# Window attention of the third layer on 64x64 blocks of all tiles, and paired query slots in routed attention

**Profile.** One profiled execution on the slowest core, in us unless ns is written; L12 is line 12 of the kernel. 1 busy time (PEld: TensorE's weight loads), 2 busy tenths in 40 slices (PEclk: granted clock), 3 DMA queues, 4 the chain that ended last, 5 costly groups with the idle time before them and its releaser, 6 DMA issues. The chain is left out here.

```text
span 2659.3 us, 50920 instructions; the slowest of 8 cores (2625.4 to 2659.3 us)
## 1 busy us (share of the span) xinstructions
PE 2135.6 (80%) x17680; PEld 1388.8 (52%) x17680; DVE 1740.3 (65%) x4991; ACT 1592.6 (60%) x3575; POOL 781.8 (29%) x799
## 2 busy tenths in 40 slices
PE   5999957886499747849999999969374888888886
PEld 3655545555255535625555555647252556656655
DVE  3999926765499738936666666421344777777775
ACT  3999916775388615526777777523132666756664
POOL 1000025652100010023333333000105665756751
PEclk7999969998699957879999999979666999989997
DMA  3221111000100002474444443010003111111100
GB/s 103 72 73 58 57 60 30 18 22 7 61 18 17 12 21 89 127 162 109 100 97 102 99 101 70 1 64 1 20 2 98 44 36 47 51 35 46 27 20 9
DMA packets 97880, 145.38 MB, mean 55 GB/s; under 512 B 14237, under 2 KB 65226, under 8 KB 96426
## 3 DMA queue, kind: packets, MB, share of 16 engines
q1 hardware_dynamic: 97370, 141.58, 20.4%
q0 software_dynamic: 256, 0.52, 0.1%
HBM read 103.78 MB, written 24.71 MB: 48 GB/s over the span
## 5 line engine op out<-in xcount | busy, mean ns | idle before, releaser
L645 PE MATMUL l2a_att_ps<-l2a_att_kT,l2a_att_qT 128*128 128x512 f32 (+3 forms) x768 | 309.9, 513 | 38.6 <-DVE l2a_att_qT L768 28.6
L787 DVE CUSTOM_DVE_ANT_0 l2a_att_s<-l2a_att_ps,mask 128x128 f32<-128x128 f32 (+7 forms) x256 | 192.5, 752 | 103.1 <-PE l2a_att_ps L649 61.9
L731 ACT ACTIVATE l2a_att_s<-l2a_att_s,l2a_att_least 128x128 f32<-128x128 f32 (+7 forms) x256 | 195.8, 765 | 36.1 <-DVE l2a_att_least L787 36.1
L645 PEld LDWEIGHTS l2a_att_ps<-l2a_att_kT,l2a_att_qT 128*128 128x128 f32 x768 | 128.0, 194 | 122.8 <-issue 107.4
L737 ACT ACTIVATE l2a_att_pT<-l2a_att_ps 128x512 f32<-128x512 f32 (+1 forms) x192 | 93.2, 487 | 139.2 <-PE l2a_att_ps L663 139.1
L589 POOL TENSOR_TENSOR l2a_att_kT<-l2a_att_k_raw,l2a_att_k_code 128x512 f32<-128x512 f32 x32 | 37.0, 1157 | 443.4 <-PE l2a_att_ps L649 267.3
L1190 PE MATMUL l3f_layers_ps<-l3f_layers_wqkv,l3f_layers_hT 128*128 128x512 f32 x288 | 154.9, 665 | 13.9 <-DMA l3f_layers_wqkv<-in_L_ffn_Wqkv 13.9
L787 DVE CUSTOM_DVE_ANT_0 l0a_att_s<-l0a_att_ps,l0a_att_bias 128x1024 f32<-128x1024 f32 x128 | 155.3, 1215 | 11.9 <-DMA l0a_att_bias<-l0a_vec 11.5
L731 ACT ACTIVATE l0a_att_s<-l0a_att_s,l0a_att_least 128x1024 f32<-128x1024 f32 x128 | 148.5, 1160 | 17.1 <-DVE l0a_att_least L787 17.0
L811 DVE SCALAR_TENSOR_TENSOR l2a_att_s<-l2a_att_s,l2a_att_factor 128x128 f32<-128x128 f32 (+7 forms) x128 | 112.4, 878 | 63.6 <-ACT l2a_att_s L743 61.6
L663 PE MATMUL l0a_att_ps<-ident,l0a_att_s 128*128 128x128 f32 x1024 | 140.8, 281 | 9.1 <-DVE l0a_att_s L808 2.6
(11 more groups left out here) (532 smaller groups left out, 5712.1 us busy)
## 6 DMA issues: line engine op xcount, KB each, us to landing
l2a_att_q_raw<-l2a_q SPq DMA_DIRECT2D x32, 512.0 KB
l0a_att_bias<-l0a_vec SPq DMA_DIRECT2D x16, 960.0 KB
l3f_layers_wqkv<-in_L_ffn_Wqkv SPq DMA_DIRECT2D x6, 1536.0 KB, 8.9
l2a_q<-l2a_route_q_stage SPq DMA_DIRECT2D x8, 1024.0 KB, 5.3
l2a_k<-l2a_route_k_stage SPq DMA_DIRECT2D x8, 1024.0 KB, 5.3
l2a_att_k_raw<-l2a_k SPq DMA_DIRECT2D x16, 512.0 KB
l2a_att_k_raw<-l2a_k SPq DMA_DIRECT2D x32, 256.0 KB
l2a_att_k_code<-l2a_code SPq DMA_DIRECT2D x32, 256.0 KB
```

Source lines behind the costliest of these rows:

```text
L645: mm = pe.matmul(banks[:, j // BANK, 0:m], qT[b][:, at:at + P], kT[b][:, j:j + m], start=True, stop=(slots == 1))
L731: act.activation(x, x, ACT.Exp, bias=least[:, n % BUFS, slot:slot + 1], scale=-1.0, accum_out=total[:, n % BUFS, slot:slot + 1]).then_inc( ...
L787: dve.tensor_tensor_reduce(s[:, n % BUFS, slot, 0:n_keys], source, add, 1.0, 3.0e38, ALU.add, ALU.min, least[:, n % BUFS, slot:slot + 1]). ...
```

**Old kernel.**

| | us |
|---|---|
| time, median of 3 runs (2641.46 to 2760.42) | 2644.06 |
| time of the profiled execution | 2661.05 |
| its span, slowest core (the cores lie at 2625.4 to 2659.3) | 2659.3 |
| TensorE busy | 2135.6 (80%) |
| VectorE busy | 1740.3 (65%) |
| ScalarE busy | 1592.6 (60%) |
| GpSimd busy | 781.8 (29%) |
| first to last matmul of routed attention's scores, start times | 1175.3 and 1704.1 |
| first index load of the gather, start | 1888.76 |
| first matmul of the window attention, start | 1908.2 |
| last write of the window attention's output, start | 1986.8 |

**Reference program.**

```python
# L2: routed attention: 16 heads, 4 nodes, each query uses its top 2 nodes (its two "slots")
for n in range(K_NODES):
    p = pos[..., n]                               # position among the members of node n
    qr, kr = rotate(q, p), rotate(k, p)
    scores = einsum('bhid,bhjd->bhij', qr, kr) * SCALE
    scores = where(causal & member[n], scores, NEG)
    outs.append(softmax(scores) @ v)
y = (tk_w[..., None] * take_along_axis(stack(outs), tk_idx)).sum(axis=3)   # the two slots, weighted

# L3: windows of 64 rows that start every 32 rows; 16 heads of 8 elements
qkv = (x @ w_qkv + b_qkv)
idx = arange(nw)[:, None] * 32 + arange(64)[None, :]
scores = einsum('bhnqd,bhnkd->bhnqk', q[:, :, idx], k[:, :, idx]) / sqrt(8)
ow = einsum('bhnqk,bhnkd->bhnqd', softmax(scores), v[:, :, idx])
o = ow.reshape(b, nw * 64, c)[:, :l] @ w_out + b_out
```

**Modification.** Routed attention: a job with at most 512 keys is one unit for both slots, slot 0 in its first bank and slot 1 in its second; the node matmuls use row group 0 for the first and 32 for the second. A unit comes free when its last slot has been read. The third layer's gather and attention become one phase: the window rows are gathered first, into a tile of the phase, while weights load; all four tiles are turned, projected and evacuated together; scores are 64x64 blocks by four groups of four heads, in row and column tiles of TensorE; the mask goes away; a ones column in the values gives the sums; the loop over tiles has the scores of the next tile ahead of the turn of this one; ScalarE takes the copies of the turned blocks, and the division comes once at the end.

```diff
     def units(n):
         n_keys = keys(jobs[n % J][1])
-        return [(slot, n_keys) for slot in range(slots)]
+        if slots > 1 and n_keys <= BANK:
+            return [((0, 1), n_keys)]
+        return [((slot,), n_keys) for slot in range(slots)]
+    def of_slot(n, slot):
+        return slot % len(units(n))
+    def last_read(n, i):
+        return n * slots + (slots if len(units(n)) == 1 else i + 1)
...
-                for i, (slot, w) in enumerate(units(n)):
-                    if slot != part:
+                for i, (its, w) in enumerate(units(n)):
+                    if i != part:
                         continue
                     use = units_before[n] + i
                     if use >= UNITS:
-                        pe.wait_ge(unit_read, use - UNITS + 1)
+                        pe.wait_ge(unit_read, last_read(*unit_uses[use - UNITS]))
...
+                    chunks = [(slot * L + qt * P, j, min(BANK, w - j)) for slot in its for j in range(0, w, BANK)]
+                    for bank, (at, j, m) in enumerate(chunks):
+                        mm = pe.matmul(banks[:, bank, 0:m], qT[b][:, at:at + P], kT[b][:, j:j + m], start=True, stop=(slots == 1))
                     if slots > 1:
+                        for bank, (at, j, m) in enumerate(chunks):
+                            rows = slice(bank * ROW_TILE, bank * ROW_TILE + nodes)
+                            mm = pe.matmul(banks[:, bank, 0:m], q_node[b][rows, at:at + P], k_node[b][rows, j:j + m], start=False, stop=True)
                     mm.then_inc(scored, 1)
...
-def gather_phase(nc, S, name, x_rows, own_rows, window_rows, win_tok):
...
+        @block.gpsimd
+        def _(pool):
+            pool.memset(v[:, :, :, :, D:], 1.0)
+            pool.wait_ge(index_loaded, 32)
+            for i, (to, landed) in enumerate(((win_tok, windows), (S.x_tok, rows))):
                 for t in range(NTL):
+                    pool.indirect_dma_start(to[:, t, :], None, x_rows, ...).then_inc(landed, 16)
+            pool.drain().then_inc(v_ready, 1)
+            pool.wait_ge(rows, 16 * NTL)
...
+            for i in (1, 0):
+                pe.matmul(ps[:, 1 + i, :], w[:, i * E:(i + 1) * E], hT[:], start=True, stop=True).then_inc(projected, 1)
...
+            def scores(n):
+                pe.wait_ge(projections_read, 2)
                 pe.wait_ge(kh_ready, n + 1)
+                pe.wait_ge(scores_read, n)
+                for g in range(GROUPS):
+                    rows = slice(g * P // GROUPS, (g + 1) * P // GROUPS)
+                    for i in range(2):
+                        mm = pe.matmul(ps[i * W:(i + 1) * W, g, 0:IN_GROUP * W], q[rows, n * P + i * W:n * P + (i + 1) * W],
+                                       kh[rows, n, i, :, :].rearrange("p j n -> p (j n)"), start=True, stop=True)
+                mm.then_inc(scored, 1)
...
+            def product(n):
+                pe.wait_ge(v_ready, 2)
+                pe.wait_ge(pT_ready, 2 * n + 2)
+                for i in range(PAIRS):
+                    for odd in range(2):
+                        rows = slice(odd * W, (odd + 1) * W)
+                        for win in range(2):
+                            mm = pe.matmul(ps[win * W:(win + 1) * W, 6 + odd, (n * PAIRS + i) * (D + 1):(n * PAIRS + i + 1) * (D + 1)],
+                                           pT[rows, n % 2, i, win * W:(win + 1) * W], v[rows, n, win, 2 * i + odd, :], start=True, stop=True)
+                mm.then_inc(multiplied, 1)
+            scores(0)
+            for n in range(NTL):
+                if n + 1 < NTL:
+                    scores(n + 1)
+                turns(n)
+                product(n)
...
+            for n in range(NTL):
+                act.wait_ge(scores_read, n + 1)
+                act.activation(s[:, n % 2], s[:, n % 2], ACT.Exp, scale=-1.0).then_inc(p_ready, 1)
...
+                dve.tensor_reduce(low[:, n % 2, :].rearrange("p (g j) -> p g j", g=GROUPS), ps[:, 0:GROUPS, 0:IN_GROUP * W].rearrange("p g (j n) -> p g j n", n=W), AX, ALU.min)
                 dve.drain()
+                for g in range(GROUPS):
+                    mm = dve.tensor_tensor(s[:, n % 2, IN_GROUP * g:IN_GROUP * (g + 1), :], ps[:, g, 0:IN_GROUP * W].rearrange("p (j n) -> p j n", n=W),
+                                           bcast(low[:, n % 2, IN_GROUP * g:IN_GROUP * (g + 1)], 2, W), ALU.subtract)
+                mm.then_inc(scores_read, 1)
...
```

More of the change, by code:

```diff
@@ L443, in attention_phase @@
     units_before, turned_before = counter(lambda n: len(units(n))), counter(lambda n: len(quads(n)))
+    unit_uses = [(n, i) for n in range(LAST) for i in range(len(units(n)))]
     copied_before = [counter(lambda n: len(quads(n)) > i) for i in range(2)]
@@ L552, in _ @@
                         if pair:
-                            sp.wait_ge(unit_read, units_before[first_job(pair - 1, b) + NT])
+                            sp.wait_ge(unit_read, slots * (first_job(pair - 1, b) + NT))
                         row = bias_rows[h, :]
@@ L639, in scores @@
                     if use >= UNITS:
-                        pe.wait_ge(unit_read, use - UNITS + 1)
[L642 to L645, removed]
+                        pe.wait_ge(unit_read, last_read(*unit_uses[use - UNITS]))
+                    banks = unit_banks(use)
+                    chunks = [(slot * L + qt * P, j, min(BANK, w - j)) for slot in its for j in range(0, w, BANK)]
+                    for bank, (at, j, m) in enumerate(chunks):
+                        mm = pe.matmul(banks[:, bank, 0:m], qT[b][:, at:at + P], kT[b][:, j:j + m], start=True, stop=(slots == 1))
                     if slots > 1:
-                        for j, m in chunks:
-                            rows = slice(j // BANK * ROW_TILE, j // BANK * ROW_TILE + nodes)
-                            mm = pe.matmul(banks[:, j // BANK, 0:m], q_node[b][rows, at:at + P], k_node[b][rows, j:j + m], start=False, stop=True)
+                        for bank, (at, j, m) in enumerate(chunks):
+                            rows = slice(bank * ROW_TILE, bank * ROW_TILE + nodes)
+                            mm = pe.matmul(banks[:, bank, 0:m], q_node[b][rows, at:at + P], k_node[b][rows, j:j + m], start=False, stop=True)
                     mm.then_inc(scored, 1)
@@ L727, in exp @@
                 for slot in its:
-                    act.wait_ge(unit_read, units_before[n] + slot + 1)
+                    act.wait_ge(unit_read, n * slots + slot + 1)
                     x = s[:, n % BUFS, slot, 0:n_keys]
@@ L779, in lowest @@
                     dve.wait_ge(turned, turned_before[n - BUFS + 1])
[L780 to L788, removed]
+                use = units_before[n] + of_slot(n, part)
+                dve.wait_ge(scored, use + 1)
+                dve.sem_inc(entered, 1)
+                first = part * BANK if len(units(n)) < slots else 0
+                source = unit_banks(use).rearrange("p a n -> p (a n)")[:, first:first + n_keys]
+                dve.tensor_tensor_reduce(s[:, n % BUFS, part, 0:n_keys], source, add, 1.0, 3.0e38, ALU.add, ALU.min,
+                                         least[:, n % BUFS, part:part + 1]).then_inc(unit_read, 1)
             def factors(n):
@@ L2032, in _, with window_attention_phase @@
                 dve.drain()
-def gather_phase(nc, S, name, x_rows, own_rows, window_rows, win_tok):
+def window_attention_phase(nc, S, name, x_rows, own_rows, window_rows, w_qkv, b_cols, b_v, head_rows, O):
+    H, D, W = 16, 8, 64
+    TW = NTL * P
+    GROUPS, IN_GROUP, PAIRS = 4, 4, H // 2
+    scale = -1.0 / float(np.sqrt(D))
     with ExitStack() as ctx:
         sb, sem, ps = phase_tools(nc, ctx, name)
-        index = sb("index", [P, 2, NTL], I32)
-        loaded, gathered = sem("loaded"), sem("gathered")
+        index, win_tok = sb("index", [P, 2, NTL], I32), sb("win_tok", [P, NTL, E])
+        w, cols, nbq = sb("w", [P, 3 * E]), sb("cols", [P, 2]), sb("nbq", [P, 1])
+        bv = sb("bv", [P, E])
+        own, own_in_group = sb("own", [P, H]), sb("own_in_group", [P, IN_GROUP])
+        hT, q, k = sb("hT", [P, TW]), sb("q", [P, TW]), sb("k", [P, TW])
+        kh = sb("kh", [P, NTL, 2, IN_GROUP, W])
+        v = sb("v", [P, NTL, 2, H, D + 1])
+        s, pT = sb("s", [P, 2, H, W]), sb("pT", [P, 2, PAIRS, P])
+        low, inv = sb("low", [P, 2, H]), sb("inv", [P, 2, NTL, PAIRS])
+        index_loaded, windows, rows, loaded = sem("index_loaded"), sem("windows"), sem("rows"), sem("loaded")
+        h_turned, hT_ready, projected, projections_read = (sem(n) for n in ("h_turned", "hT_ready", "projected", "projections_read"))
+        groups_ready, kh_ready, v_ready, scored, scores_read = (sem(n) for n in ("groups_ready", "kh_ready", "v_ready", "scored", "scores_read"))
+        p_ready, turned, pT_ready, multiplied = (sem(n) for n in ("p_ready", "turned", "pT_ready", "multiplied"))
         block = ctx.enter_context(nc.Block())
@@ L2044, in _ @@
         def _(sp):
```

(141 more changed lines are left out.)

**Predicted.** The prediction took TensorE to bound routed attention, and the third layer's serial tiles to fill no engine. Savings on one core add: 2644 - 15 - 44 = 2585 us, range 2563 to 2610.

**Effect.** Faster: a run takes 3.3% less time than it did.

The changed kernel takes 2557.13 us, median of 4 runs (2550.53 to 2565.39). Against the kernel before the ratio is 0.9666, 95% interval 0.9645 to 0.9686: faster by 3.3%, some 88 us, where 59 were forecast.

A forecast was written before the change was run, and what follows sets the result against it.

The forecast's parts named there:

- 15 us forecast: Routed attention: second node matmuls of 64 short jobs hide behind the first, 0.23 us each on average, saving 15 us.
- "a little" of TensorE's idle time: Routed attention: deeper slot buffering for short jobs may return a little of TensorE's 5 idle us in a 240 us window.
- hiding: Routed attention, short jobs: back-to-back node matmuls on different row groups save 0.22 to 0.38 us less some 0.07, average 0.23.
- 44 us forecast: Gather and third-layer attention: about 99 us before, estimated at 55 us after the change, so 44 us less.
- five steps: Third layer: 11 us to the rows, 7 to first scores, 6 to first turn, four tiles of 7, 3 for the end.
- The term for the product matmuls of 64x64: Third layer: 64 product passes a tile take 2 to 4 us, from 224 such matmuls elsewhere at 34 ns each.
- The rival, VectorE starved: Routed attention: scoring both slots ahead starves VectorE, TensorE waits 1.5 us more per short job, 2696 us; slower given 0.02.

**Why the prediction was wrong.**

The prediction said faster, for the right two stretches and with the right places for the two savings, but it forecast 59 us (2585, range 2563 to 2610), and about 88 came (2557.13 us). The main cause of the outcome is the third layer's attention, whose stretch fell from 98.2 to 43.2 us (medians over the cores, index load to output), chiefly because its rows are projected and its keys spread once for all tiles, because its tiles overlap, and because its blocks are smaller. Routed attention, 538.8 to 500.4 us, is the second, and its term was the one that was mis-sized most.

**Routed attention: 15 us forecast, 38 measured.** The step that failed said that a job with at most 512 keys saves only the node matmul of its second slot (the bf16 matmul over four rows that adds the routing mask), which hides behind the first slot's, 0.23 us a job; besides that it expected no more than "a little" of TensorE's idle time. Three things were saved. Runs that took back one part each separate them; a head took 32.84 us before and 30.51 after:

| | a head, us | 16 heads, us |
|---|---|---|
| wait and buffering: both slots in one unit, but in the old order f32, node, f32, node (32.84 to 32.23) | 0.61 | 9.8 |
| fewer changes between f32 and node matmuls: order f32, f32, node, node, both node matmuls on one row group (32.23 to 31.04) | 1.19 | 19.0 |
| node matmuls beside each other on two row groups (31.04 to 30.51) | 0.53 | 8.5 |

These sum to 37.3 of the stage's 38.4 us; the rest lies in its start and end. The forecast term itself, hiding, was too large: 0.13 us a short job, not 0.23. The 0.22 to 0.38 us that a record of a node matmul shows is not what a second one beside it saves; that is its columns, 128 to 512 of them at 2.4 GHz (granted clock 1.00), which make up the 0.53 us. The largest term was not in the sum at all. With f32, node, f32, node inside one unit a 128-key job's scores took 1.05 us, with f32, f32, node, node 0.70, though the same matmuls ran (0.05 us of the difference is the second row group). TensorE lost about 0.15 us on average at a change between matmuls over 128 rows and those over 4 rows. The Trainium skill, "TensorEngine Tiling (Array Packing)", section Tiling Modes, says that changing the tiling mode, not just the tile, drains TensorE, and that different tiles can work in parallel. These runs agree with both: 1.19 us a head for eight more changes, 0.53 us a head for a second row group.

The trace of the kernel before held this:

```profile
1507.94 0.66 PE L663 MATMUL l2a_att_ps<-ident,l2a_att_s 128*128 128x128 f32 x4
1508.43 0.39 PE L645 MATMUL l2a_att_ps<-l2a_att_kT,l2a_att_qT 128*128 128x128 f32 x2
1508.75 0.22 PE L649 MATMUL l2a_att_ps<-l2a_att_k_node,l2a_att_q_node 4*128 4x128 bf16 x1
1508.90 0.55 PE L663 MATMUL l2a_att_ps<-ident,l2a_att_s 128*128 128x128 f32 x3
...
1514.52 1.77 PE L645 MATMUL l2a_att_ps<-l2a_att_kT,l2a_att_qT 128*128 128x512 f32 x4 [0.68 <-DVE l2a_att_least L787]
```

From start to start, four turns (transposes by matmul) of 128 columns took 0.49 us, 0.12 each; the two records of 128-column scores ahead of the node matmul took 0.32, 0.16 each; and the node matmul took 0.15 until the next turns, where its 128 columns are 0.05 us at 2.4 GHz. And the idle time was read from a window of 240 us as "5 us", while the stage is 539 us long: the wait of 0.68 us for VectorE came once in each head, 10 us in all, and in the changed kernel it is gone. (The row of 0.39 us that the prediction took for two node matmuls of 512 columns was one of 512 and one of 384, since a merged row shows the form of its first record; two of 512 take 0.39 us as well.)

**Third layer: 44 us forecast, 55 measured.** The mechanism held: window rows first and weights beside them, all tiles projected at once, smaller blocks, tiles that overlap. The new stretch was forecast in five steps, and these compare as follows on the slowest core: 11 us until the rows are there (measured 8.7), 7 to the first scores (7.2), 6 more to the first turn (5.4), 28 for four tiles (20.5), 3 for the end (1.8). The step that failed is the tile: 7 us were put for one, and it took 5.66, the last 4.6. Of the 45.3 us that the loop from first scores to output lost, 19.5 are the projection and the spreading of keys, which the kernel before did between tiles (without them for three tiles its loop took 52.3 us instead of 71.8), 14.1 the overlap (with the tiles in turn the new loop takes 40.6 us instead of 26.5), and 11.7 are left for the smaller blocks. The granted clock over the loop differed between these kernels (0.69 before, 0.76 without the three projections, 0.53 to 0.56 with the tiles in turn, 0.55 to 0.77 in the changed one), and its share in the last two terms was not measured apart. The term for the product matmuls of 64x64, "2 to 4 us" a tile, was right at its low end: 64 of their passes took 1.89 us.

**Not slower.** The rival, VectorE starved while TensorE scores two slots ahead of the turn, did not occur: TensorE was busy 445.00 of 445 us, and VectorE had slack at 330.72.

**To carry to other kernels.**

Where TensorE is the bound, busy time itself is not a floor: count how often it changes between matmuls of different row tiling, and group those of one kind; here half of the saving of a stage (19 of 38 us) came from two fewer changes in each short job. Read the cost of a small matmul from start to start of its neighbours, not from the length of its record, and scale an idle time to the whole stage. In a short serial phase look for work that each tile repeats between the last use of one and the first use of the next; leaving it out of three tiles gave 19.5 us here, overlapping the tiles 14.1.

**What the runs showed of the hardware.**

- A change between f32 matmuls over 128 rows and bf16 matmuls over 4 rows cost about 0.15 us on average (1.19 us for eight), more than the 0.12 us that a turn of 128 columns takes in a run of four.
- Two bf16 matmuls of 512 columns over 4 rows each took 0.39 us on two row groups and 0.60 us on one, where one takes 0.38.
- The third layer's loop of the changed kernel ran at a granted clock of 0.55 to 0.77, different from core to core, between the two levels of 1.2 and 2.4 GHz; the kernel before had 0.69 on all cores. At 0.58 the loop took 27.5 us, at 0.77 23.5. On the slowest core, where the clock stood at 0.50 in the tiles, eight transposes took 1.97 us, against 1.04 us in the kernel before at 1.00. Ahead of the fall TensorE had waited 3.58 us for VectorE between the first two tiles' scores. The new loop is shorter in spite of that.
